# Last stage of a GRU, expert and ternary FFN kernel: where Pool issues the four gathers of a round

### Which function is being tuned?

```python
def _L0_ffn_ref(x, ...):             # x: (32, 128, 128), 12 experts, top 2
    ys = _geglu(xf @ Ws1 + bs1) @ Ws2 + bs2
    logits = (xf @ Wr + br) / TAU
    top_val, top_idx = jax.lax.top_k(logits, 2)
    top_w = jax.nn.softmax(top_val, axis=-1)
    ...
    return (ys + yr).reshape(B, T, Dm)     # yr: weighted sum of the two experts' rows

def _L1_cond_ref(x, h0, Wx, Wh, b):
    xW = jnp.einsum('ntd,dh->nth', x, Wx) + b
    def step(prev_h, xw_t):
        next_h = jnp.tanh(prev_h @ Wh + xw_t)
        return (next_h, next_h)
    ...

def _L1_ffn_ref(x, ...):
    h = layernorm(x, ln1_w, ln1_b)
    h = bitlinear(h, w1, b1)               # rounds x by its row maximum, w to -1, 0, 1
    h = jax.nn.gelu(h, approximate=False)
    h = layernorm(h, ln2_w, ln2_b)
    return bitlinear(h, w2, b2)

x = x + _L0_ffn_ref(_L0_cond_ref(x, cond_1024, ...), ...)
x = x + _L1_ffn_ref(_L1_cond_ref(x, cond_1024, ...), ...)
```

### What was edited?

For rounds 2 to 12 of the loop the first two gathers stood ahead of the variances; now all four stand between the power and the means, as they did already for the rounds before 2. The order of the gathers, their number and the semaphores stay as they are.

```diff
             for m in range(-1, PAIRS + 3):
-                if 2 <= m < PAIRS - 3:
-                    collect(m + 3, 0)
                 if m >= 1:
 
                     if valid(m - 1, 0, PAIRS):
...
                     if m >= 2:
                         pool.wait_ge(to_int_ready, m - 1)
                     pool.tensor_tensor(rsq[:, :], var_e[:, :], minus_half[:, :], ALU.pow).then_inc(rsq_ready, 1)
-                if m < 2:
+
+                if m + 3 < PAIRS:
                     collect(m + 3, 0)
                 if m + 3 < PAIRS:
                     collect(m + 3, 1)
```

### What does the profiler show before the change?

One profiled execution on the slowest core, in us unless ns is written; L12 is line 12 of the kernel. 1 busy time (PEld: TensorE's weight loads), 2 busy tenths in 40 slices (PEclk: granted clock), 3 DMA queues, 4 the chain that ended last, 5 costly groups with the idle time before them and its releaser, 6 DMA issues.

```text
span 697.1 us, 19987 instructions
## 1 busy us (share of the span) xinstructions
PE 594.4 (85%) x5417; PEld 466.0 (67%) x5418; DVE 491.0 (70%) x2327; ACT 308.9 (44%) x1197; POOL 259.8 (37%) x590
## 2 busy tenths in 40 slices
PE   1899999999999999995899999999757889888853
PEld 1666666666666666664789898988646678677632
DVE  3678888888888887887755555555312789898886
ACT  0333333333333333331434344443212688888874
POOL 3045555544455544456000000000056666674221
PEclk9999999999999999997899999999955565767755
DMA  5911111001111110103222121212121111211001
GB/s 152 390 34 32 32 32 32 28 20 32 32 32 32 32 28 20 32 32 115 61 71 76 61 75 60 75 61 74 39 57 53 40 47 54 60 56 49 24 16 30
DMA packets 33908, 39.75 MB, mean 57 GB/s; under 512 B 6706, under 2 KB 30410, under 8 KB 33494
## 3 DMA queue, kind: packets, MB, share of 16 engines
q1 hardware_dynamic: 28912, 30.21, 13.6%
q0 software_dynamic: 4096, 8.40, 4.2%
q10 hardware_dynamic: 870, 0.79, 0.3%
HBM read 23.62 MB, written 13.63 MB: 53 GB/s over the span
## 4 chain that ended last, share of the span: by engine, by line
PE 54%; DVE 17%; issue 10%; ACT 6%; POOL 6%; DMA 3%; SPq 1%; DVEq 1%; ACTq 0%; POOLq 0%
PE bank L682 27%; PE bank L903 12%; POOL we_sb L615 3%; PE bank L694 3%; PE bank L971 2%; PE bank L670 2%; DVE s_act L1333 2%; ACT g_c L1042 2%; DVE g_e_p L1287 2%; DMA we_sb<-slots_out,slot 2%; DVE g_rh_p L1270 2%; PE bank L874 1%; DVE xt_sb L1605 1%; PE bank L938 1%; PE bank L949 1%
## 5 line engine op out<-in xcount | busy, mean ns | idle before, releaser
L615 POOL DMA_INDIRECT we_sb<-slots_out,slot x64 | 66.5, 1040 | 200.4 <-DMA slots_out<-e_y 175.6
L682 PE MATMUL bank<-bias,ones_b 128*128 128x256 bf16 (+1 forms) x434 | 104.8, 249 | 0.0
L1480 DVE SCALAR_TENSOR_TENSOR e_act<-bank,be_col,e_gl 128x256 f32<-128x256 f32 x129 | 54.5, 477 | 54.6 <-ACT e_gl L1103 50.0
L903 PE MATMUL bank<-xg_t,we_sb 128*128 128x256 f16 x774 | 92.8, 275 | 0.0
L903 PEld LDWEIGHTS bank<-xg_t,we_sb 128*128 x774 | 76.4, 99 | 9.0
L971 PEld LDWEIGHTS bank<-r_t,rwh_sb 128*128 128x128 f32 x254 | 62.3, 288 | 28.3 <-ACT r_t L1183 22.8
L597 POOL DMA_INDIRECT slots_in<-h_tok,sent x64 | 73.9, 1155 | 17.4 <-issue 16.9
L971 PE MATMUL bank<-r_t,rwh_sb 128*128 128x32 f32 x254 | 64.5, 344 | 11.7 <-ACT r_t L1183 10.9
L1042 ACT ACTIVATE g_c<-bank 128x32 f32<-128x32 f32 x128 | 25.2, 197 | 101.3 <-PE bank L682 101.3
L565 POOL TENSOR_SCALAR hot_q<-iota_e,tix 128x12 f32<-128x12 f32 x64 | 20.7, 329 | 128.1 <-DVE tix L1326 128.1
L682 PEld LDWEIGHTS bank<-g_rh_p,w_prod 128*128 128x128 f16 x384 | 27.9, 98 | 58.4 <-DVE g_rh_p L1270 24.5
(11 more groups left out here) (214 smaller groups left out, 1448.2 us busy)
## 6 DMA issues: line engine op xcount, KB each, us to landing
xg<-slots_in SPq DMA_DIRECT2D x43, 128.0 KB, 2.1
slots_out<-e_y SPq DMA_DIRECT2D x43, 128.0 KB, 1.9
e_gl<-in_we SPq DMA_DIRECT2D x32, 144.0 KB, 2.2
we_sb<-in_we SPq DMA_DIRECT2D x1, 2304.0 KB
res<-in_x_tok SPq DMA_DIRECT2D x1, 2048.0 KB, 11.9
res<-x SPq DMA_DIRECT2D x16, 128.0 KB
out<-o_sb SPq DMA_DIRECT2D x32, 64.0 KB, 1.7
xt_sb<-in_x_t SPq DMA_DIRECT2D x1, 1792.0 KB, 7.5
```

What stands on the lines that cost most here:

```text
L615: pool.indirect_dma_start(out=y_got[:, k, 2 * m + p, :], out_offset=None, in_=slots_out, in_offset=bass.IndirectOffsetOnAxis(ap=slot[:, k, ...
L682: return pe.matmul(dst, w, v, start=False, stop=False, skip_group_check=True)
L903: mm = pe.matmul(ps[:, n * T_ROWS:(n + 1) * T_ROWS], we1_p[:, ds(e * (2 * HR) + (at + w_part * W_LO), P)], xg_t[p][:, x_part, :], start=(n ...
L1480: dve.scalar_tensor_tensor(e_act[p][:, c, :], up_ps[p][n][:, at:at + T_ROWS], be1_col[:, c, ds(i, 1)], e_gl[p][:, c * T_ROWS:(c + 1) * T_R ...
```

### How fast was the old version?

| | before |
|---|---|
| time, median of 3 | 699.48 us |
| profiled execution, its time | 698.97 us |
| its span | 697.1 us |
| PE busy in the span | 594.4 us (85%) |
| DVE busy | 491.0 us (70%) |
| ACT busy | 308.9 us (44%) |
| POOL busy | 259.8 us (37%) |
| mean granted clock of TensorE | 0.876 |
| gathers (line 615) | x64, 66.5 us busy, 1040 ns each |
| 560 to 640 us: busy of PE, DVE, ACT, POOL | 72.1, 71.9, 66.9, 51.0 us |

### Faster or slower?

The kernel needs nearly the same time, 0.36% more.

The kernel after takes 701.15 us (median of 20 runs) where the kernel before, beside it on the same chips, takes 698.79 us (median of 20). The ratio is 1.0036, with a 95% interval of 1.0028 to 1.0045: 2.4 us slower.

What follows compares the result with a forecast made beforehand. The prediction took one dependency loop through VectorE, ScalarE and Pool, handed around once per round, to bound the last stage. From 699.5 us, adding 6 for late means and subtracting 2 gained early gave 703.5 us, range 699.5 to 708.5.

Steps and rivals of the forecast that it cites:

- 6 us lost in the steady rounds: Last stage, ten rounds: late means cost about 7 us, counted as 6 because TensorE hides some.
- 2 us gained early: Second power: variances can start near 536.3 instead of 540.31, 4 us earlier; half counted because of TensorE's chain.
- the gathers in front cost nothing: Steady rounds, means to variances: gather in front ends at 612.95, ScalarE's last square at 612.96, so variances could hardly start earlier.
- The stretch that they enter has room for less than two more: Power to means: the means wait 1.97 us more for the gelu; two more gathers need 2.5 to 3.2 us, estimated 2.7.
- the means come about 0.7 us late, ten rounds pay: Steady rounds: means about 0.7 us late, passed on by the loop through the squares; ten rounds, about 7 us.
- How much of the loss hides behind TensorE where its clock is low: Where low-clocked TensorE is the slower one, some of the about 7 us is hidden, so 6 us is counted.

### Why was the prediction right?

The prediction said slower, 703.5 us with a range of 699.5 to 708.5, from 6 us lost in the steady rounds and 2 us gained early. Measured were 701.15 us, 2.4 us slower than before. The direction and the mechanism hold: the means come late because of the gathers in front of them, and the second power comes early. The larger term was taken too high, and one premise, that the gathers in front cost nothing, holds only for the later rounds.

**The main cause.** In rounds 3 to 12 the fourth gather behind the power ends after the gelu, and Pool gives the means late. With one gather of each of these rounds put back in front of the variances, so that three stood behind the power, and all else as in the changed kernel, the time was 696.61 us in place of 701.15 us (ratios 0.9961 and 1.0036 to the kernel before): that one gather a round costs more than the whole change does. A second pair of kernels, both with the second power as before, gives 1.0048 with four gathers behind and 0.9994 with three. So the fourth costs 4 to 5 us (3.8 and 5.2 by the ratios), and the early second power gives 1 to 2 us of it back (2.3 with three behind, 0.8 with four). The 2.3 us are clear of the noise; the 0.8 us by themselves are not.

**The stretch that the gathers leave costs nothing: right for the later rounds only.** That was read from one round in which the gather in front ended at 612.95 us and ScalarE's last square at 612.96 us. Over the seven rounds 6 to 12 it held: from the means to the variances it took 2.72 us before and 2.68 us with no gather in front; Pool waits up to 2.47 us for the squares in that place instead. In three rounds just after the second power it did not hold. In one of them Pool and ScalarE had before:

```profile
565.17 1.39 POOL L615 DMA_INDIRECT we_sb<-slots_out,slot  x1 [0.30 <-issue]
566.59 0.42 POOL L635 TENSOR_SCALAR var_e<-ssq 128x4 f32<-128x4 f32 x1
```

```profile
565.53 0.20 ACT L1161 ACTIVATION_READ_ACCUMULATOR s_gl<-bank 128x1 f32 x1
```

The squares were complete at 565.73 us and the variances started 0.86 us later, behind the gather; in the two rounds before this one they started 0.89 and 0.38 us late. After the change they started about 0.1 us behind the squares. So the change also gives back a little in these rounds: from the third power to the sixth the means came 2.5 us later in sum, and the rounds grew by only 1.1 us.

**The stretch that they enter has room for less than two more.** This was right. Before, the means waited 1.65 to 2.40 us for the gelu in the ten rounds; one gather with its gap fits into that, two, which take 2.5 us, do not. It is a threshold: with three behind and one in front, the second power left as it was, the time was 0.9994 (0.9980 to 1.0009) of before, and the means still waited 0.40 us or more for the gelu. The fourth costs all of it. A price per gather would have put half of the loss on the third.

**The size of the loss, 6 us, was too high.** The step that was mis-sized is "the means come about 0.7 us late, ten rounds pay". Over the ten rounds the means came 0.54 us later in the mean (0.82 in the first three, 0.42 in the other seven), and the rounds grew by 4.4 us in sum; the timed pairs give 4 to 5 us. Two things made the lateness less than 0.7. The third and fourth gather took 0.95 us each, the price of one in front, and not the 1.09 and 1.31 us of those just behind the power, which had been averaged in; together with their gaps they are 2.5 us and not 2.7. And the round picked for the sum had its means 4.87 us behind the power, where the seven rounds 6 to 12 had 5.00 us in the mean and up to 5.31 us: four gathers take a fixed 5.4 us there and are less late in the long rounds. The power itself took 1.40 us in the mean in place of 1.15 us, while the start of the variances to the start of the power shrank by 0.15 us. That is 0.1 us in sum, and it is no part of the fourth gather's price: with three behind, where the time was that of before, the stretch from the start of the variances to the end of the power was as long (1.85 and 1.89 us in the two kernels, against 1.82 with four behind and 1.75 before). The forecast also started from 699.5 us, where the median of the 20 runs is 698.79 us, so 0.7 us of its distance to the measured time is that.

**The gain of the early rounds was about half of what the wait promised, as counted.** The prediction had the second power 4 us earlier and kept 2. In the trace it came 6.63 us behind the first in place of 10.81 us, 4.2 us earlier. At the third power 3.1 us were left (15.78 against 18.84 us) and at the fourth, behind the first of the late means, 2.4 us (25.11 against 27.55 us); the timed pairs give 0.8 and 2.3 us. The prediction halved the gain for TensorE's chain of steps, without a figure; that the half came out so well is in part luck. What the trace shows of it is that VectorE, having done its scaling early, had to wait 1.59 us before its first hidden layer:

```profile
538.81 0.61 DVE L1547 SCALAR_TENSOR_TENSOR ln<-bank,rsq,ln1b_sb 128x128 f32<-128x128 f32 x2 [3.26 <-POOL rsq L637]
541.01 0.75 DVE L1543 SCALAR_TENSOR_TENSOR xt_sb<-bank,dq,b_sb 128x512 f32<-128x512 f32 x1 [1.59 <-remote]
```

Counted from the first power, the scaling began at 7.71 us (538.81 - 531.10) in place of 11.89, 4.2 us earlier, and the hidden layer at 9.91 us in place of 12.42, 2.5 us earlier. The layer takes its input from TensorE's matmul. Here the trace says only "remote"; the trace of the kernel with three gathers behind the power, whose start is the same, has the same wait and names TensorE:

```profile
542.33 0.75 DVE L1545 SCALAR_TENSOR_TENSOR xt_sb<-bank,dq,b_sb 128x512 f32<-128x512 f32 x1 [1.51 <-PE bank L950]
```

```profile
541.24 0.63 PE L972 MATMUL bank<-r_t,rwh_sb 128*128 128x32 f32 x2 [0.29 <-ACT r_t L1184]
541.68 0.61 PE L950 MATMUL bank<-w_q,q_t 128*128 128x512 bf16 x1
```

TensorE reaches the matmul of the hidden layer behind steps of the recurrence, and each of these waits for ScalarE's tanh of the step before.

**The early part doesn't stand by itself.** With four gathers behind the second power and two in front from the next round on, the time was 0.9994 (0.9979 to 1.0010) of before. In its trace the next round's gathers in front waited 1.55 us for the late landed ones, and the variances behind them started 1.94 us after the squares were ready. In the whole change the next round has no gathers in front, and keeps 3.1 us of the lead at the third power where that kernel kept 1.1. That this wait is the whole reason for the missing gain is not shown.

**What stays open.** There is one trace of each kernel, and it need not be of a typical run: with three behind the profiled run took 699.15 us where the median of its five runs is 696.61, and with only the early part 696.11 where the median is 699.14. With at most three behind, the mean round was 9.23 to 9.43 us, and the start of the stage itself moved by 3 us between traces. The two values for the early gain, 0.8 and 2.3 us, cannot be told apart from one value between them. How much of the loss hides behind TensorE where its clock is low, for which the prediction took off 1 us, was not measured by itself.

### What carries over to other kernels?

When filler work of an in-order engine is moved between two small jobs on which others wait, measure the idle time in front of each job over several rounds and fill it up to that, counted in whole fillers: below it they are free, and the first that goes over costs its excess, in every round (here up to 0.9 us, 4 to 5 us over ten rounds). Look at the first rounds by themselves too: here a place that was free in the steady rounds held the loop up by up to 0.9 us in the first. An experiment that changes one round alone can create a new wait in the next, so read its trace before its time is taken for the price of the part.

### What did the hardware show that was not expected?

The power on Pool is the same instruction each time (128x4), but it took 1.04 us in some rounds and up to 1.66 us in others. In the longest one of the kernel after it began within 0.01 us of an operation of VectorE on 128x512 with two tensor inputs in SBUF, and so did a second one of 1.66 us, at 644.86:

```profile
585.38 1.66 POOL L637 TENSOR_TENSOR rsq<-var_e,minus_half 128x4 f32<-128x4 f32 x1
```

```profile
585.39 0.74 DVE L1552 SCALAR_TENSOR_TENSOR xt_sb<-xt_sb,means,ln2w_sb 128x512 f32<-128x512 f32 x1
```

In the kernel before, a power that had begun 0.28 us ahead of the same VectorE operation took 1.05 us, and the variances, begun while one was running, took 0.74 us in place of 0.23:

```profile
575.25 0.74 POOL L635 TENSOR_SCALAR var_e<-ssq 128x4 f32<-128x4 f32 x1
576.07 1.05 POOL L639 TENSOR_TENSOR rsq<-var_e,minus_half 128x4 f32<-128x4 f32 x1
```

```profile
575.16 0.74 DVE L1553 SCALAR_TENSOR_TENSOR xt_sb<-xt_sb,means,ln2w_sb 128x512 f32<-128x512 f32 x1
...
576.35 0.74 DVE L1553 SCALAR_TENSOR_TENSOR xt_sb<-xt_sb,means,ln2w_sb 128x512 f32<-128x512 f32 x1
```

In these rounds the small operation of Pool that starts behind or with this operation of VectorE ends some 0.1 to 0.9 us after that one's end. The order of the starts does not settle every case. In eight rounds of the kernel before the power began 0.24 to 0.28 us ahead of the 128x512 operation, and 0.25 to 0.29 us behind another operation of VectorE with two tensor inputs in SBUF, the sum of the gathered rows. It took 1.04 or 1.05 us in six of them, and 1.26 and 1.23 us in the other two. One of those two:

```profile
585.62 1.26 POOL L639 TENSOR_TENSOR rsq<-var_e,minus_half 128x4 f32<-128x4 f32 x1
```

```profile
585.36 0.61 DVE L1538 SCALAR_TENSOR_TENSOR x<-we_sb,pick_w,y_sum 128x128 f32<-128x128 f32 x2
585.88 0.75 DVE L1553 SCALAR_TENSOR_TENSOR xt_sb<-xt_sb,means,ln2w_sb 128x512 f32<-128x512 f32 x1
```

This power ends 0.91 us after the end of the sum, as the one of 1.66 us ends 0.91 us after its neighbour; why six others were not held is open. VectorE's 128x512 operation took 0.74 or 0.75 us in all eight rounds. This is read from single rows; no run here took VectorE's operations away. The Trainium skill, page "SBUF — State Buffer", section "SBUF: two separate sides", says that VectorE and GpSimd share one pair of SBUF ports under an exclusive lock, that a VectorE operation with two SBUF inputs takes it against a GpSimd operation that reads SBUF, and that whoever starts first keeps it for the whole instruction. The rows in which Pool's operation starts behind VectorE's and takes longer agree with that. The six powers of 1.04 or 1.05 us behind the sum do not show it, and neither does VectorE's operation, which was not slower where a power had begun ahead of it and ran on.
